# Layer-norm scale and offset in the stacks: a two-scalar instruction rewritten as a two-tensor instruction with the offset broadcast

## What was changed

One instruction of `normalise`, which computes `xn = xm * lng + lnb` over 128 channels by 256 tokens, is replaced. Before, scale and offset are both operands of one value per partition. After, the scale is still one value per partition, and the offset is a second tensor operand, the same column broadcast along the 256 tokens. Waits, signals and order stay.

```diff
                     dve.wait_ge(xm_done, G - 2)
                     wait(dve, hg_mm, G - 3)
-                    nc.vector.tensor_scalar(xn[:, :], xm[:, :], lng[:, Lf:Lf + 1], lnb[:, Lf:Lf + 1],
-                                            ALU.mult, ALU.add).then_inc(xn_done, 1)
+                    nc.vector.scalar_tensor_tensor(xn[:, :], xm[:, :], lng[:, Lf:Lf + 1],
+                                                   lnb[:, Lf:Lf + 1].to_broadcast([P, PAIR]), ALU.mult, ALU.add
+                                                   ).then_inc(xn_done, 1)
```

## What the kernel has to compute

```python
def ffn_layer(x, g, bln, W1, b1, W2, b2):
    mu = x.mean(-1, keepdims=True)
    var = ((x - mu) ** 2).mean(-1, keepdims=True)
    xn = (x - mu) / jnp.sqrt(var + 1e-05) * g + bln
    hg = xn @ W1 + b1
    a, gate = jnp.split(hg, 2, -1)
    return a * jax.nn.gelu(gate, approximate=False) @ W2 + b2
for i in range(DEPTH):      # DEPTH = 6
    x = attn_layer(shift_tokens(x), Wqkv[i], q_scale[i], k_scale[i], Wo[i]) + x
    x = ffn_layer(shift_tokens(x), ln_g[i], ln_b[i], W1[i], b1[i], W2[i], b2[i]) + x
```

## Baseline

| what | value |
|---|---|
| median of 3 runs | 4419.15 us (4416.14 to 4420.21) |
| profiled execution, own time | 4423.62 us |
| its span | 4421.8 us |
| TensorE matmul busy | 3957.9 us, 90% |
| VectorE busy | 3575.2 us, 81% |
| ScalarE busy | 3136.0 us, 71% |
| GpSimd busy | 2115.4 us, 48% |
| mean granted TensorE clock | 0.965 of full speed |

### Profiler output for the unedited kernel

One profiled execution on the slowest core, in us unless ns is written; L12 is line 12 of the kernel. 1 busy time (PEld: TensorE's weight loads), 2 busy tenths in 40 slices (PEclk: granted clock), 3 DMA queues, 4 the chain that ended last, 5 costly groups with the idle time before them and its releaser, 6 DMA issues. The chain is left out here.

```text
span 4421.8 us, 102915 instructions
## 1 busy us (share of the span) xinstructions
PE 3957.9 (90%) x42075; PEld 2781.0 (63%) x42136; DVE 3575.2 (81%) x4406; ACT 3136.0 (71%) x4048; POOL 2115.4 (48%) x1191
## 2 busy tenths in 40 slices
PE   3799999999999999965999969999999999999997
PEld 2567777777777777752333336777776777777775
DVE  4588888888888888847767648888888888888885
ACT  1477777777787787732666647777877877777774
POOL 0465555555555555520000025565555555555552
PEclk6799999999999999977999989999999999999998
DMA  1211111111111111101000011111111111111110
GB/s 32 76 55 32 53 38 33 57 32 48 43 35 56 38 33 34 32 15 44 15 15 19 11 65 57 33 48 43 36 54 38 33 57 32 48 43 33 34 33 25
DMA packets 102491, 171.51 MB, mean 39 GB/s; under 512 B 27644, under 2 KB 70008, under 8 KB 100264
## 3 DMA queue, kind: packets, MB, share of 16 engines
q1 hardware_dynamic: 102184, 167.16, 12.8%
HBM read 48.03 MB, written 4.26 MB: 12 GB/s over the span
## 5 line engine op out<-in xcount | busy, mean ns | idle before, releaser
L1052 POOL TENSOR_TENSOR f_rot<-f_rot 128x1024 f32<-128x1024 f32 x192 | 453.1, 2360 | 488.4 <-DVE f_rot L865 488.4
L1065 POOL TENSOR_TENSOR f_kn<-f_rot,f_ny 128x1024 f32<-128x1024 f32 x192 | 367.6, 1914 | 620.7 <-DVE f_ny L940 620.7
L860 DVE TENSOR_TENSOR f_rot<-f_ps,f_tab 128x1024 f32<-128x1024 f32 x384 | 464.6, 1210 | 190.5 <-PE f_ps L501 150.2
L1060 POOL TENSOR_TENSOR f_rot<-f_rot 128x1024 f32<-128x1024 f32 x192 | 454.8, 2369 | 138.0 <-DVE f_rot L865 138.0
L1475 ACT ACTIVATE ca_pt<-ca_ps 128x256 f32<-128x256 f32 (+3 forms) x928 | 337.2, 422 | 257.7 <-PE ca_ps L1549 152.0
L1056 POOL TENSOR_TENSOR f_prob<-f_prob,f_sinv 128x1024 f32<-128x1024 f32 x192 | 365.8, 1905 | 211.9 <-DVE f_sinv L903 211.9
L865 DVE TENSOR_TENSOR f_rot<-f_ps,f_tab 128x1024 f32<-128x1024 f32 x384 | 466.1, 1214 | 0.0
L1638 DVE TENSOR_REDUCE ca_mpart<-ca_ps 128x1 f32<-128x1024 f32 (+7 forms) x384 | 337.9, 908 | 158.1 <-PE ca_ps L1509 78.4
L770 ACT ACTIVATE f_aT<-f_ps 64x1024 f32<-64x1024 f32 x384 | 391.2, 1019 | 95.5 <-PE f_ps L592 88.1
L763 ACT ACTIVATE f_sq<-f_ps 128x1024 f32<-128x1024 f32 x192 | 197.0, 1026 | 361.7 <-DVE f_rot L865 361.5
L744 ACT ACTIVATE f_qT<-f_ps 64x1024 f32<-64x1024 f32 x384 | 389.6, 1015 | 70.8 <-PE f_ps L509 68.6
(11 more groups left out here) (164 smaller groups left out, 8329.3 us busy)
## 6 DMA issues: line engine op xcount, KB each, us to landing
f_vB<-f_vA SPq DMA_DIRECT2D x192, 384.0 KB, 3.6
f_vB<-f_vA SPq DMA_DIRECT2D x192, 128.0 KB, 3.4
f_w_qkv<-in_Wqkv SPq DMA_DIRECT2D x12, 1536.0 KB, 8.4
f_xst<-za SPq DMA_DIRECT2D x192, 64.0 KB, 1.8
f_w_o<-in_Wo SPq DMA_DIRECT2D x12, 512.0 KB, 4.8
f_w<-in_W SPq DMA_DIRECT2D x12, 341.0 KB
f_rope<-in_rope SPq DMA_DIRECT2D x2, 1536.0 KB, 11.8
parts_scratch<-ca_part SPq DMA_DIRECT2D x6, 512.0 KB, 2.6
```

Of the source, the lines that this page charges most:

```text
L860: nc.vector.tensor_tensor(rot1[:, x, :].rearrange("p (h d) -> p h d", d=DH), src, cos.to_broadcast([P, HEADS, DH]), ALU.mult)
L1052: nc.gpsimd.tensor_tensor(rot1[:, 0, :], rot1[:, 0, :], rot2[:, 0, :], ALU.add).then_inc(q_add, 1)
L1060: nc.gpsimd.tensor_tensor(rot1[:, 1, :], rot1[:, 1, :], rot2[:, 1, :], ALU.add).then_inc(k_add, 1)
L1065: nc.gpsimd.tensor_tensor(heads(kn[:, e, :]), heads(rot1[:, 1, :]), each_head(ny[:, HEADS:2 * HEADS]), ALU.mult).then_inc(k_n, 1)
```

## On the chip

New time over old: 1.0033, so close to no change.

The kernel became a little slower: 4433.8 us median (4428.05 to 4436.43), against 4419.6 us for the kernel before in the same comparison. The ratio is 1.0033, with a 95% interval of 1.002 to 1.0046, so 9 to 20 us more. The profiled execution took 4436.43 us, its span is 4434.6 us, and TensorE's granted clock is 0.965 in both profiles.

The account below looks back on a forecast made before the run. TensorE's weight transposes were taken to wait for VectorE's attention sum, behind the scale and offset. Removing that wait gave 4419 - 89 = 4330 us; likeliest 4333 us, as first and last pairs may gain less, range 4308 to 4375.

Parts of the forecast that it names:

- That the old instruction was waiting for GpSimd: Scale and offset on VectorE, once per pair of tiles: its 2.17 us are a wait for GpSimd's 2.36 us addition, not work.
- That the new form would take 0.5 to 0.6 us beside GpSimd: New scale and offset on VectorE: 0.5 to 0.6 us, priced by a quarter of a 2.07 us product, 0.52 us.
- The worth of the wait: Transposes of the weights on TensorE: with VectorE about 1.65 us earlier, TensorE gains 0.9 us per pair, 89 us in all.
- The way to the other side: New form and GpSimd's additions slow each other: 2.7 us instead of 2.17, 50 us more, 4469 us; chance of slower 0.03.

## Review

### Why the prediction was wrong

The main cause of the measured outcome: in both forms the scale and offset waits for the GpSimd addition that is running when it starts, in 90 of the 96 pairs, so the change removed no wait; and when the addition is done, the new form goes through its 256 columns at 1.04 ns each where the old one took 0.52 ns, 0.135 us more in a usual pair. The 96 records of the instruction sum to 210.9 us instead of 198.3, 12.6 us more, and this stands on the path: the transposes of the softmax weights on TensorE wait for VectorE's attention sum, which comes behind the scale and offset, and waited 101.3 us instead of 89.5. The kernel went from 4419.6 to 4433.8 us.

- **That the old instruction was waiting for GpSimd: right.** With GpSimd's addition held back until the scale and offset was done, the old form took 0.41 us in all 96 pairs instead of a median of 2.14, and the kernel took 4332.39 us against 4418.52 us.
- **That the new form would take 0.5 to 0.6 us beside GpSimd: wrong, and this is the step that failed.** It took 2.27 us by the median. The prediction took VectorE's 1024-column product of two SBUF operands, 2.07 us long, as an instruction that keeps one length beside GpSimd, and divided it by four. The same length every time looked like work. It was the same wait every time: that product starts 0.91 us after GpSimd's product of the keys in pair after pair, and ends about 1.08 us after it; in the very first tile, where it started first, it took 1.22 us, and GpSimd's product 2.94 instead of 1.90 us. The chosen price was itself an example of the collision that the change was thought to avoid, and the timeline of the kernel before has the start and end of both. That a quarter of it, 0.52 us, lies near the 0.48 us that the new form takes when no addition runs is luck.
- **For the new form, where its operands lie decides the wait.** With GpSimd untouched, and the new form reading one of its two tensors from PSUM (the offset left out), it took 0.48 us in the middle of GpSimd's addition, and the kernel took 4331.06 us. With both tensors in SBUF the median is 2.27 us. In the kernel before, the gate of the feed-forward part showed it already: the same form with one operand in PSUM, 475 ns by the median and never above 485. The place of the operands alone does not settle it for other instructions: the old form reads one tensor, from SBUF, and waited, while the softmax reduction behind it also reads one tensor from SBUF and took its usual 1.21 us in the middle of the addition. Whether a second SBUF tensor that is no broadcast waits too, no run shows. The Trainium skill has this rule on the page "SBUF — State Buffer", section "Who interferes with whom": a VectorE instruction with two SBUF inputs, or in a mode that uses both ports, contends with a GpSimd instruction that reads SBUF, and the one that issues second blocks until the first is done. The trace agrees: in one pair of the changed kernel the scale and offset started 0.29 us after the addition's start and ended 0.28 us after its end.
- **The worth of the wait: right.** The prediction took 0.9 us per pair, 89 us in all, and the likeliest time as 4333 us, if VectorE came free 1.65 us earlier. With the wait gone, the kernel took 4336.67 us (addition held back, new form), 4332.39 us (addition held back, old form) and 4331.06 us (new form, one operand in PSUM), and the transposes' wait fell from 89.5 us to 7.5 or 7.6. The chain was read rightly; the change did not take the wait out of it.
- **The way to the other side: the right place, the wrong mechanism and size.** The prediction allowed that the new form would slow down beside GpSimd by the two streams, to 2.7 us and 4469 us. The new form did not slow GpSimd's addition, which kept its mean of 2360 ns. The cost was the rate behind the wait, 0.135 us per pair and not 0.53. With 512 columns instead of 256 the new form's median grew by 266 ns, the old form's by 134 ns, and the old form over 512 columns gave the changed kernel's time, 4432.03 us. The Trainium skill gives a reason on the page "VectorE: DVE Perf Modes", section "Mode 2×_2P — use both read ports for one tensor": an instruction with one SBUF tensor can read it through both ports, two 32-bit values per cycle, and one with two tensors cannot. The two rates measured here, 0.52 and 1.04 ns per column, agree; no run here looks at the ports themselves.

### What to carry to other kernels

Before a VectorE instruction's length is used as a price, look at what GpSimd was doing at its start and end: a length that never varies can be a wait that never varies, and the shortest record in the trace, taken where nothing runs beside it, is the better price for the work. This rewrite left the instruction in the collision: it waited with one SBUF tensor and two scalars, and with two SBUF tensors. The ways out that the runs show are to let GpSimd start after it (82 us gained with the new form, 86 with the old) or to read one operand from PSUM (87 us, with the offset left out). Spreading a per-partition constant into a second tensor operand also halved the rate, from 0.52 to 1.04 ns per column, and that cost shows when the instruction is on the path.

### What was not expected of the hardware

- Where VectorE's and GpSimd's instructions collide here, the second waits until the whole of the first is done, in both directions. The long VectorE product of the queries waits for GpSimd's product of the keys in 190 of 192 tiles. The 256-column table product on GpSimd usually takes 1.71 us, since it starts while VectorE's long product still holds it up; in four records with nothing in the way, the first two tiles of the run among them, it took 0.72 us.
- The free records differ by only 73 ns between the forms at 256 columns (484 against 411, the shortest records), although half the rate is worth 133 ns there; at 512 columns they differ by 207 ns (752 against 545). From these four lengths the old form has an estimated 60 ns more of fixed length when it runs free, and behind the wait this does not show (135 ns at 256 columns). Why stays open.
